# Earlier value weights, a shorter lag of the first values, and moments of the second batch taken ahead

**Trace summary.** One profiled execution on the slowest core, in us unless ns is written; L12 is line 12 of the kernel. 1 busy time (PEld: TensorE's weight loads), 2 busy tenths in 40 slices (PEclk: granted clock), 3 DMA queues, 4 the chain that ended last, 5 costly groups with the idle time before them and its releaser, 6 DMA issues.

```text
span 1838.4 us, 34464 instructions; the slowest of 8 cores (1829.3 to 1838.4 us)
## 1 busy us (share of the span) xinstructions
PE 1787.3 (97%) x12018; PEld 738.0 (40%) x12018; DVE 835.3 (45%) x1490; ACT 903.2 (49%) x1568; POOL 189.8 (10%) x186
## 2 busy tenths in 40 slices
PE   4999999999999999997999999999999999999999
PEld 3444433333333333333444444333433333333344
DVE  6678334344443444447415883343443434334343
ACT  6232465556555555565221324555566555565500
POOL 0366100000000000000003670000000000000000
PEclk9999999999999999999999999999999999999999
DMA  9554511121264222226463544111112642121263
GB/s 266 89 111 97 149 25 36 36 48 36 45 181 88 36 47 36 36 36 147 129 201 112 115 95 132 24 25 36 36 27 48 158 93 36 24 36 25 46 186 136
DMA packets 104995, 150.11 MB, mean 82 GB/s; under 512 B 58880, under 2 KB 59136, under 8 KB 98176
## 3 DMA queue, kind: packets, MB, share of 16 engines
q1 hardware_dynamic: 97056, 97.18, 18.6%
q0 software_dynamic: 7776, 50.74, 16.8%
HBM read 156.07 MB, written 25.30 MB: 99 GB/s over the span
## 4 chain that ended last, share of the span: by engine, by line
PE 93%; DMA 5%; SPq 1%; DVE 1%; issue 0%; ACT 0%; DVEq 0%; ACTq 0%
PE P L361 53%; PE P L448 12%; PE P L384 8%; PE P L404 7%; PE P L313 6%; PE P L412 3%; DMA s_kT<-x 2%; PE P L336 1%; PE P L356 1%; DMA rec<-s_RR 1%; DMA s_XS<-rec 1%; DMA part<-s_R 1%; PE P L298 0%; DMA s_RS<-s_Z 0%; PE P L323 0%
## 5 line engine op out<-in xcount | busy, mean ns | idle before, releaser
L361 PE MATMUL P<-s_w,s_xnT 128*128 128x512 bf16 x4096 | 945.5, 381 | 12.3 <-DVE s_R L581 12.3
L862 ACT ACTIVATE s_Z<-P,s_negm 128x512 bf16<-128x512 f32 (+3 forms) x1280 | 692.4, 624 | 495.5 <-PE P L384 495.5
L581 DVE SCALAR_TENSOR_TENSOR s_R<-P,s_wcol,s_R 128x512 f32<-128x512 f32 x512 | 384.1, 751 | 601.3 <-PE P L361 601.2
L361 PEld LDWEIGHTS P<-s_w,s_xnT 128*128 128x128 bf16 x4096 | 374.5, 98 | 524.2 <-issue 120.4
L448 PE MATMUL P<-s_xnT,s_w 128*128 128x512 bf16 x1024 | 226.2, 379 | 0.9 <-DVE s_kT L584 0.9
L404 PE MATMUL P<-s_Z,s_vh 128*32 128x512 bf16 (+3 forms) x2560 | 179.0, 350 | 0.0
L384 PE MATMUL P<-s_qo,s_kT 64*128 64x512 bf16 (+3 forms) x1280 | 173.2, 349 | 2.0 <-DVE s_aug L735 2.0
L884 POOL DMA_DIRECT2D s_w<-wex x36 | 19.2, 533 | 1325.9 <-PE P L361 1325.9
L448 PEld LDWEIGHTS P<-s_xnT,s_w 128*128 128x128 bf16 x1024 | 97.7, 98 | 127.1 <-issue 13.5
L818 ACT ACTIVATE s_XS<-s_R 128x1024 bf16<-128x1024 bf16 x32 | 33.8, 1056 | 212.0 <-POOL s_R L918 212.0
L361 PE MATMUL P<-s_w,s_qo 128*128 128x512 bf16 x512 | 122.4, 382 | 0.0
(11 more groups left out here) (83 smaller groups left out, 758.1 us busy)
## 6 DMA issues: line engine op xcount, KB each, us to landing
s_w<-wex POOLq DMA_DIRECT2D x36, 1024.0 KB, 8.9
s_R<-x SPq DMA_DIRECT2D x64, 256.0 KB, 5.5
s_kT<-x SPq DMA_DIRECT2D x22, 512.0 KB, 7.8
s_w<-wqk POOLq DMA_DIRECT2D x8, 1024.0 KB, 9.7
s_kT<-s_R SPq DMA_DIRECT2D x128, 64.0 KB, 2.0
s_qo<-s_R SPq DMA_DIRECT2D x128, 64.0 KB, 2.0
s_XS<-rec SPq DMA_DIRECT2D x32, 256.0 KB, 4.7
part<-s_R SPq DMA_DIRECT2D x32, 256.0 KB, 5.1
```

The source lines that it names most:

```text
L361: mm = t.matmul(bank[:, 0:512], src[:, fc * L + tt * 128: fc * L + (tt + 1) * 128], wsl[:, fc * 512:(fc + 1) * 512], start=(fc == 0 and e ...
L581: v.scalar_tensor_tensor(a, bank[:, 0:512], wcol[:, tt * 8 + e: tt * 8 + e + 1], a, op0=ALU.mult, op1=ALU.add).then_inc(s_ac, 1)
L862: a = sc.activation(pt(m, kp, h)[:, off:512], P[2 + kp * 2 + h][:, off:512], AF.Exp, bias=negm[:, c:c + 1])
```

**Old kernel.**

| what | value |
|---|---|
| median of the timed runs | 1835.96 us (lowest 1834.55) |
| the profiled execution's own time, its span | 1839.92 us, 1838.4 us |
| spans of the eight cores in it | 1829.3 to 1838.4 us |
| TensorE busy | 1787.3 us (97%) |
| VectorE, ScalarE busy | 835.3 us (45%), 903.2 us (49%) |
| queue of SyncE's transfers | 97.18 MB in 18.6% of 16 engines' span |
| queue of GpSimd's transfers (weights) | 50.74 MB in 16.8% of 16 engines' span |
| a step of the first stage on TensorE, in the chain of waits | transposes 0.47, values 1.73, gate 0.18 us |
| TensorE busy from 830 to 880 us, by the windows of 10 us | 9.55, 7.19, 7.95, 6.40, 5.25 us |

**Reference program.**

```python
xn = _layernorm(x, axis=-1)              # x: (16, 2048, 1024)
x = x + _L0_attn_ref(xn, ...) + _L0_ffn_ref(xn, ...)

# _L0_attn_ref: 16 heads of 64
q = apply_rope(heads(x @ Wq.T + bq)) * scale
k = apply_rope(heads(x @ Wk.T + bk))
v = heads(x @ Wv.T + bv)
dots = jnp.einsum("bnih,bnjh->bnij", q, k)
dots = jnp.where(mask, jnp.float32(-100000.0), dots)      # causal
o = jnp.einsum("bnij,bnjh->bnih", _softmax(dots), v)
return merge(o) @ Wo.T + bo

# _L0_ffn_ref: 8 experts, every one computed
gate = _softmax(x @ gate_w + gate_b)
weights = gate * (gate >= 0.1); weights = weights / weights.sum(-1)
out = sum(weights[:, e:e + 1] * (x @ expert_w[e] + expert_b[e]) for e in range(8))
```

**Change tried.** Five things change. The values and the gate of a tile follow two tiles behind its transposes, not five (LAG_V). The load of the first half of the value weights is issued at once, not after the third tile of x has landed, and SyncE issues the fourth and later tiles only when the second has landed. VectorE takes the moments of the second batch's tiles 0 to 7 in slot 16 of each run of 20 slots of the first attention (three tiles in slots 150 to 154 before), and ScalarE and VectorE make their eight scales and shifts with one instruction each; the loop of the tail keeps tiles 8 to 15, four tiles ahead, not three. SyncE issues tiles 9 and 10 ahead of the reciprocals' store and tiles 11 and 12 ahead of their spreading, not all seven behind both. In the attention of both batches scale_out runs in slot 18 of 20, not 12.

```diff
--- before.py
+++ after.py
@@ -23,7 +23,7 @@
 NQ = 4
 NSLOT = 160
 FILL = (10, 14)
-LAG_V = 5
+LAG_V = 2
 LAG_T = 2
 LAG_W = 9
 WIN0 = (0, 2, 6, 12)
@@ -31,7 +31,7 @@
 
 def moment_slot(m):
 
-    return {150: 0, 152: 1, 154: 2}.get(m)
+    return m // 20 if m % 20 == 16 else None
 
 
 def slot_list():
@@ -750,11 +750,15 @@
                 if dc > 0:
                     if WIN0[win] + ds == 6:
                         recip(s, dc - 1)
-                    if WIN0[win] + ds == 12:
+                    if WIN0[win] + ds == 18:
                         scale_out(s, dc - 1)
                 if s == 0 and moment_slot(m) is not None:
                     moments(1, moment_slot(m))
             sums(s, NP - 1, NWIN - 1)
+            if s == 0:
+                v.wait_ge(s_rs, NT + NP)
+                v.scalar_tensor_tensor(nmr[:, 0:NP], mvar[:, 0:2 * NP:2], -1.0, rstd[:, 0:NP],
+                                       op0=ALU.mult, op1=ALU.mult).then_inc(s_nm, NP)
             for kind, icol, e, tt in tail_steps(s):
                 if kind == "moe":
                     evict(s, icol, e, tt)
@@ -763,9 +767,10 @@
                     if tt == (7 if s == 0 else 11):
                         scale_out(s, NP - 1)
                     if s == 0:
-                        shift(1, tt)
-                        if tt + 3 < NT:
-                            moments(1, tt + 3)
+                        if tt >= NP:
+                            shift(1, tt)
+                        if NP <= tt + 4 < NT:
+                            moments(1, tt + 4)
                 elif kind == "wo":
                     evict(s, icol, e, tt)
                 elif kind == "bv":
@@ -867,9 +872,10 @@
                     out_rows(s, pd, pw)
             out_rows(s, NP - 1, NWIN - 1)
             if s == 0:
-                root(1, 0)
+                sc.wait_ge(s_va, NT + NP)
+                sc.activation(rstd[:, 0:NP], lr2[:, 0:NP], AF.Sqrt).then_inc(s_rs, NP)
                 for k in range(NT + 1):
-                    if k + 1 < NT:
+                    if NP <= k + 1 < NT:
                         root(1, k + 1)
                     if k < NT:
                         normalise(1, k)
@@ -890,7 +896,6 @@
             g.dma_start(out=Z[:, half * 4096:(half + 1) * 4096], in_=wv_d[half]).then_inc(s_wv[half], 16)
 
         g.dma_start(out=idb[:, :], in_=idn_d).then_inc(s_id, 16)
-        g.wait_ge(s_x[2], 16)
         load_v(0)
         g.dma_start(out=gws[:, :], in_=gw_d).then_inc(s_gw, 16)
 
@@ -993,6 +998,9 @@
 
         for tt in range(NT):
             x_load(0, tt)
+            if tt == 2:
+
+                y.wait_ge(s_x[1], 16)
         for dst, src in ((bqk, bqk_d), (gbt, gb_d), (eye, eye_d), (scl, scl_d)):
             y.dma_start(out=dst[:, :], in_=src).then_inc(s_cf, 16)
         tables()
@@ -1050,8 +1058,19 @@
             y.wait_ge(s_sc, 2 * NSLOT * (s + 1))
             if s == 0:
                 x_load(1, 8)
+            def more_x(tt):
+
+                y.wait_ge(s_xn, NT + 1 if tt == 9 else NT + tt - 8)
+                x_load(1, tt)
+
             send_sums(s, NP - 1, NWIN - 1)
+            if s == 0:
+                more_x(9)
+                more_x(10)
             send_recip(s, NP - 1)
+            if s == 0:
+                more_x(11)
+                more_x(12)
             spread_recip(s, NP - 1)
 
             def part_load(tt):
@@ -1059,9 +1078,8 @@
                             in_=part_d[s, tt * 128:(tt + 1) * 128, :]).then_inc(s_pl[tt // 4], 16)
 
             if s == 0:
-                for tt in range(9, NT):
-                    y.wait_ge(s_xn, NT + 1 if tt == 9 else NT + tt - 8)
-                    x_load(1, tt)
+                for tt in range(13, NT):
+                    more_x(tt)
                 y.wait_ge(s_xn, 2 * NT)
             for tt in range(NT):
                 part_load(tt)
```

**Estimate beforehand.** TensorE, busy for 97% of the span, was taken to bound the kernel. From 1836 us, 8 us for the start and 7 us for the tail were subtracted, nothing for the later scaling, giving 1821 us, range 1811 to 1832 us.

**Outcome.** The kernel needs nearly the same time, 0.44% less.

The changed kernel takes 1828.57 us (median), the kernel before 1836.4 us in the same comparison: a ratio of 0.9956, 95% interval 0.9937 to 0.9974, so about 8 us faster and inside the range of 1811 to 1832 us. One execution in six of each kernel ran slow, at a lower clock on one die; the medians count it, the ratio does not. The profiled execution took 1829.07 us, its slowest core (core 1 again) 1827.5 us; the eight cores lie between 1815.0 and 1827.5 us.

What follows compares the result with a forecast made beforehand.

Steps and rivals of the forecast that it cites:

- the start: Kernel start: only value weights and three tiles needed; value groups near 20 us, projections near 58 to 59 us; 8 us gained.
- the tail between the batches: Between the two batches' attentions: four tiles issued about ten us earlier, eight tiles' moments taken ahead; 7 us gained.
- the later scaling: Scaling moved later inside the attention: changes nothing on TensorE's path, so no gain was counted.
- That the change only wins back idle time of TensorE: Whole kernel: TensorE is busy 97% of the span, so only its idle time, about 51 us, can be won back.
- the count of tiles: At the start: six tiles had to precede the first value group before the change, only three afterwards.
- the 4 us that were put between their landing and the first group: At the start: moments, normalising and transposes add about 4 us after tiles and value weights are in at about 15 us.
- about 14 us of idle: Tail between the batches: TensorE's idle time there, of which 7 us were counted back.
- The hold at the scaling: Tail: VectorE reaches the scaling sooner and holds evictions for the reciprocals' chain, some 3 to 5 us remaining.
- the 12.3 us of waits on evictions: TensorE's waits for evictions before the change, 12.3 us, placed mostly in the tail between the two batches.
- the queueing behind them that the forecast feared: Tail, slower case: reciprocal store queues behind two tile loads, VectorE holds evictions over 10 us more; with no start gain, 1843 us.

**Why the prediction was right in the time and off in all three of its terms.**

The forecast was 1821 us: 8 us from the start, 7 us from the tail between the batches, nothing from the later scaling. The measured gain of 8 us (ratio 0.9956, interval 0.9937 to 0.9974) is about half of these 15 us, and it comes from three parts. Alone, on the kernel before, the change of the tail gave 3.9 us (ratio 0.9979), that of the start 3.3 us (0.9982) and the later scaling 2.8 us (0.9985). They add up to 10 us, which the interval of the whole holds (4.8 to 11.6 us); each has an interval of some 2 us to either side, so their order is not shown. That 1828.57 us lies inside the range of 1811 to 1832 us is in part luck: two terms that were too large are partly made good by one that was put at nothing, and without its 2.8 us the time would lie near 1831 us, just below the upper bound.

**That the change only wins back idle time of TensorE: held.** Where no idle time was removed, no time came: the second batch's attention takes 607.8 us before and after.

**The start: mechanism right, size wrong.** The forecast said that three tiles and the value weights are all that the first value group needs, that they are in at about 15 us, and that value groups begin near 20 us and projections at 58 to 59 us. On the medians of the cores the groups begin at 25.5 us and the projections at 63.6 us, where it was 29.7 and 67.1 us. The step that failed is the count of tiles, and with it the 4 us that were put between their landing and the first group: on core 1 tile 2 landed at 16.4 us, the value weights at 18.1 us, and the first group began at 25.88 us, 9.5 us after tile 2. VectorE's timeline of the changed kernel, core 1, in order, shows the statistics of tiles 0, 1 and 2, the shift of tile 0, and then statistics and shifts in turn:

```profile
5.70 1.29 DVE L520 BATCH_NORM_STATS2 s_st<-s_kT 128x6 f32<-128x512 f32 x2 [2.06 <-DMA s_kT<-x]
8.55 0.69 DVE L520 BATCH_NORM_STATS2 s_st<-s_kT 128x6 f32<-128x512 f32 x1 [1.56 <-DMA s_kT<-x]
...
16.56 0.69 DVE L520 BATCH_NORM_STATS2 s_st<-s_kT 128x6 f32<-128x512 f32 x1 [6.34 <-DMA s_kT<-x]
...
18.18 0.21 DVE L550 TENSOR_SCALAR s_nmr<-s_mvar,s_rstd 128x1 f32<-128x1 f32 x1
19.32 0.69 DVE L520 BATCH_NORM_STATS2 s_st<-s_kT 128x6 f32<-128x512 f32 x1 [0.92 <-DMA s_kT<-x]
...
20.94 0.21 DVE L550 TENSOR_SCALAR s_nmr<-s_mvar,s_rstd 128x1 f32<-128x1 f32 x1
21.11 0.69 DVE L520 BATCH_NORM_STATS2 s_st<-s_kT 128x6 f32<-128x512 f32 x1
...
22.73 0.21 DVE L550 TENSOR_SCALAR s_nmr<-s_mvar,s_rstd 128x1 f32<-128x1 f32 x1
```

A tile's shift, without which ScalarE cannot normalise it, stands in VectorE's program behind the statistics of the tile two further on. So with a lag of two the first value group needs tile 4, and with a lag of five it needed tile 7: the tile that landed at 25.1 us before the change, which the forecast took for the sixth, was the eighth that SyncE had issued; the sixth had landed at 15.24 us. With the shifts of tiles 1 and 2, and what the latter needs, moved ahead of tile 3's statistics, the groups began 1.9 us and the projections 1.7 us earlier. The rest of the miss: tiles 0 and 1, though their statistics ran at 5.70 and 8.55 us, are normalised only after tile 2 has come; and tile 2 came later than before, since its statistics start at 16.56 us, where before the change they started at 10.05 us:

```profile
10.05 0.69 DVE L520 BATCH_NORM_STATS2 s_st<-s_kT 128x6 f32<-128x512 f32 x1 [0.62 <-DMA s_kT<-x]
```

Beside it the value weights, 1 MB asked for at once, were in flight for 15.9 us (after the change, core 1: size, us from issue to landing):

```profile
s_Z<-wv POOLq DMA_DIRECT2D x1, 1024.0 KB, 15.9
```

In the first 20 us SyncE's queue (the tiles) took 49.2% of the DMA engines' time and GpSimd's queue (the weights) 38.1%. "DMA: Bandwidth & Descriptors" of the Trainium skill, section "Queues, rings and completion order", says that each DMA engine goes round-robin between the queue rows that have work, packet by packet. This trace agrees in so far as both queues move at once until tile 2 (16.4 us) and the weights (18.1 us) are in; the order of the packets is not read from it. So issuing the weights at once did not put them in front of the tiles, and by this overlap it slowed the tile that the first group needed. How much of the gain the earlier weights make was not run. Before the change tile 4 landed at 13.1 us and the value weights at 23.7 us, so by an estimate from these landings the shorter lag alone would let the groups begin near 24 us, no later than with the weights moved as well. Nor was the hold on the fourth tile run apart, which was issued at 8.5 us and landed at 19.2 us on core 1.

**The tail: right in mechanism, too large.** The forecast was 7 us from tiles issued earlier and moments taken ahead, with some 3 to 5 us left where VectorE holds evictions at the scaling. The tail fell from 66.1 to 60.8 us (median of the cores), and alone the part gave 3.9 us of the slowest core's time. The 7 us were counted from about 14 us of idle, and that was core 1's (13.8 us); the median of the eight cores was 10.3 us before and 6.1 us after. The earlier loads are what it needs: with them put back behind the reciprocals and all else changed, the tail took 66.3 us, VectorE stood 10.03 us for one tile, and the kernel's gain shrank from 8 to 3 us (ratio 0.9985, interval 0.9966 to 1.0004). Whether the loads alone would do, without the moments taken ahead, was not run. Before, the seven tiles were held in SyncE's program while the DMA engines had nothing to do: in the kernel before, from 840 to 850 us (columns: stretch, length, busy us of PE, PEld, DVE, ACT, POOL, granted clock, DMA share, GB/s),

```profile
840.00:850.00 10.00, 7.19 (x39) 3.38 (x37) 7.79 (x22) 6.17 (x10) 0.00 (x0) 0.83 0.06 1
```

a DMA share of 0.06. What is left is as forecast in kind, and there are two holds, not one. VectorE's waits in the tail of the changed kernel, core 1:

```profile
DVE s_RT L601 <- DMA s_RS<-s_Z: 6.0, 1, 6.0
...
DVE s_qo L613 <- DMA s_XS<-rec: 2.9, 1, 2.9
```

The hold at the scaling cost TensorE 4.1 us there (2.3 to 6.3 us over the eight cores), as forecast; the hold at the sums, 3.5 us more on this core and 1.4 to 4.7 us on three others, was not in it. Both transfers now run beside tile loads that SyncE issues around them. From issue to landing the spread of the reciprocals, with two tiles issued ahead of it, took 8.6 us (median of the cores after the change; 5.8 us before, 6.0 us with the loads put back behind it), and it landed 24.6 us after the attention's end, not 21.9 us. The sums' last transfer, with two tiles issued just behind it, took up to 10.2 us on one core, where it took at most 6.8 us before and 7.3 us with the loads put back. So the earlier loads bring the tiles in sooner and cost a part of that again on the reciprocals' chain.

**The later scaling: wrong.** The forecast said that it changes nothing on TensorE's path. Moved alone, it made the kernel 2.8 us faster (ratio 0.9985, interval 0.9975 to 0.9994), and the first attention, which took up to 614.0 us before, took 607.8 us on all eight cores. On core 1, the slowest of the kernel before, SyncE waited for a store of partial sums to land, so the spread of the reciprocals went out only at 572.24 us; VectorE, in order, stood 7.58 us at the scaling, evictions stood behind it, and TensorE lost 4.4 us and then 1.7 us more to a lower clock. It happened once in that attention and on some cores only; wherever the scaling ran in the later slot, in four kernels, both attentions took 607.8 us on every core. So it was not off the path, and the forecast looked for waits where it expected them. It put the 12.3 us of waits on evictions mostly in the tail; of the seven waits five, 5.6 us in all, lay there and one of 2.2 us at the end. The one at 575 us was the largest, 4.4 us.

**What to carry to other kernels.**

Count what an engine needs from the order of its program, not from the data: with the software pipeline that VectorE runs here, a lag of two tiles on TensorE waits for the fifth tile. Find the place in time of every wait in the list before calling a stretch free of waits, and on more than one core: one 4.4 us hold in 600 us of attention was worth 2.8 us of the slowest core's time, where the whole change gave 8 us. And look for transfers that wait in a queue's program behind another transfer's completion while the DMA engines are idle; here moving their issue up was what the tail needed, and less work on the engine behind them gave nothing without it. Then look at what now stands behind them in the queue: the reciprocals' spread came 2.7 us later.

**What the runs showed of the hardware.**

A hold of some us cost TensorE more than its length in these runs. After the 4.4 us hold before the change the granted clock was 0.50 (1.2 of 2.4 GHz) from 579.7 to 583.1 us: 607.8 us of undisturbed attention, 4.4 us of idle time and half of 3.4 us make 613.9 us, and 614.0 us were measured. The two holds left in the tail after the change, 3.5 and 4.1 us on core 1, were followed by the lower level too, 0.50 for 3.4 us and 0.51 for 3.5 us (columns as in the window above):

```profile
842.80:846.20 3.40, 3.40 (x15) 1.52 (x14) 2.72 (x8) 0.59 (x1) 0.00 (x0) 0.50 0.73 19
```

A longer hold cost more: in the run with the tail's loads put back, TensorE stood from 846.9 to 855 us, and its windows show the lower level from 850.3 us on and still at 855 to 860.5 us:

```profile
846.90:850.30 3.40, 0.00 (x0) 0.00 (x0) 0.00 (x0) 2.35 (x4) 0.00 (x0) 0.99 1.00 220
850.30:855.00 4.70, 0.00 (x0) 0.00 (x0) 3.08 (x8) 0.00 (x0) 0.53 (x1) 0.50 1.05 376
855.00:860.50 5.50, 5.35 (x19) 2.50 (x20) 5.00 (x11) 0.77 (x1) 0.53 (x1) 0.50 1.03 190
```

An 8 KB store of reciprocals in pieces of 8 bytes took 7.22 us before the change, with the DMA engines otherwise idle, and 6.47 us after it, with two tile loads issued some 8 us ahead of it (core 1; the median of the cores was about 5.1 us both times): the queueing behind them that the forecast feared does not show at this store. It shows at the next transfer, the reciprocals' spread, issued 5 to 7 us behind two more tile loads: 8.6 us from issue to landing, where it took 5.8 us without them.
